# A DLRM interaction tower: pair products written with a stride of four and packed by way of DRAM

## The chip, the cores and the metric

The kernel runs on one core of one Trainium2 chip. The metric is the device time of one execution in microseconds. Besides TensorE (PE), VectorE (DVE), ScalarE (ACT) and GpSimd (POOL), SyncE (SP) issues DMAs.

## What is computed

For each of 2048 samples, one row of 128 floats is taken from each of 27 tables by id (the tables have 1,000 to 125,000 rows). All 351 dot products of different rows, and 16 dense inputs, pass through a tower 367-512-256-1. Everything is fp32.

```python
e = jnp.stack([tbl_0[ids[:, 0]], ..., tbl_26[ids[:, 26]]], axis=1)      # [2048, 27, 128]
z = jnp.einsum('bfd,bgd->bfg', e, e)[:, tril_i, tril_j]                  # f > g, 351 of them
h = jnp.concatenate([z, dense_ctx], axis=1)
h = jnp.maximum(h @ W_top1 + b_top1, 0.0)
h = jnp.maximum(h @ W_top2 + b_top2, 0.0)
y = h @ W_top3
```

## The kernel before

The batch goes in 8 chunks of 256 samples, two tiles of 128 each. Chunks 1 to 6 are a hardware loop; chunk 0 and chunk 7 are written out. Each engine follows the same list of steps (STEPS_0, STEPS, STEPS_LAST), so the order of the work is written out by hand.

- **select i** (lines 338, 340): the nine smallest tables stay in SBUF, split into a high and a low part of fp32r. DVE makes one-hot columns from the ids (line 580), in 18 sets a chunk with a ring of three, and TensorE multiplies them with the table blocks (6 tables of 8 blocks and 3 of 10; two records a block) into `ps_s`. ACT copies the result to `feats`.
- **turn0 i, turn1 i** (line 350): the other 18 features are gathered by POOL with indirect DMAs (line 303), 36 a chunk. TensorE transposes them, four to a bank, and ACT copies them to `feats` (line 495) and then stages ids for the next gather.
- **product** (line 366): `feats` holds 32 slots a sample, 27 used. One matmul takes four samples: 123 stationary columns (sample, feature), 104 moving ones (sample, 26 features). Only the four diagonal blocks of 27x26 count. A group is 8 matmuls into two banks of `ps_g`, and there are two such pairs, so a group waits for the copies of the last but one. ACT copies samples 0 and 1 of each four and DVE 2 and 3 (lines 495 and 489), 27x208 each, to `blocks`. fp32 matmuls stand as two records in the profile.
- **pack** (lines 248 to 253): 14 DMAs on SP's queue bring `dense_t` and the runs of pairs from `blocks` to `packed`, from SBUF to SBUF, where the 380 rows of the contraction lie in 3 parts of up to 128.
- **layer1, layer2, layer3** (lines 381, 390, 398) of the chunk before run between the steps of this one. Their outputs `ps_m` are the second halves of the two `ps_s` banks, so layer 1 waits for ACT's copies of the selections and the next selection for ACT's ReLU.
- For the last chunk packing goes tile by tile, shared by SP (line 282) and POOL (line 317), and **last1, last2, last3** (lines 418, 431, 438) finish each tile.

SP's queue holds, per chunk: the ids for the next chunk (line 243, three DMAs, each behind the one-hot sets that free its part), the dense load (248), the packing.

Of the kernel before, what the change touches and what calls it, by code (L numbers as in the profile page):

```python
# [83 lines left out]
PRODUCTS_1 = [("product", 4), ("product", 5), ("product", 6), ("product", 7)]  # L84
# [23 lines left out]
def packing():  # L108

    runs, left = [], list(range(0, NF - 1, 2))
    for c in range(KC):
        room = size = P if c < KC - 1 else DENSE_AT
        for g in list(left):
            if 2 * (NF - 1 - g) <= room:
                runs.append((g, NF - 1 - g, c, size - room))
                room -= 2 * (NF - 1 - g)
                left.remove(g)
    assert not left  # L120
    return runs


RUNS = packing()
POOL_RUNS = [run for n, run in enumerate(RUNS) if n % 8 in (1, 4, 7)]
SYNC_RUNS = [run for run in RUNS if run not in POOL_RUNS]
REPACK = 16 * (len(RUNS) + 1)
# [6 lines left out]
def dlrm_program(nc, ids_gathered, ids_selected, tables, dense_t, w1, b1, w2, b2, w3, y):  # L134
    with ExitStack() as ctx:
# [20 lines left out]
        feats = sb("feats", [P, CHUNK, SLOT])  # L156
        blocks = sb("blocks", [P, NF - 1, CHUNK])
# [528 lines left out]
```

## Time and profile before

| | |
|---|---|
| median of 3 runs | 451.9 us (451.25 to 453.89) |
| the profiled execution, and its span | 451.35 us, 449.2 us |
| PE busy, share of the span | 384.5 us, 86% |
| DVE, ACT, POOL busy | 273.5, 215.2, 285.0 us |
| granted TensorE clock, mean | 0.996 |

An execution's time is 2.15 us more than the span from its first to its last instruction. Busy time of TensorE holds modelled ends of pipelined matmuls, so the distance between starts tells more than a duration. L366 is line 366; a group of instructions names what it writes and reads.

### The profile page before, as it was taken

To read this page: it belongs to the slowest core of one execution; us is meant where nothing else is said; L and a number is where in the kernel's file an instruction comes from. 1 tells how busy PE (TensorE), PEld (TensorE's weight loads), DVE (VectorE), ACT (ScalarE), POOL (GpSimd) and SP (SyncE) were. 2 spreads that over 40 slices of the span, in tenths; PEclk is the share of its full clock that TensorE was granted. 3 is DMA by queue.
4 is the path that set the end of the run, shared out by engine and by line. 5 is a ranking of instruction groups with operands and counts; after the bars stand their busy time and mean duration, and the time that the engine had idled before them with its cause. 6 is when DMAs were issued, how large, how long until landed. Compare 5 with 4: busy or idle time off the path is not lost.

```text
span 449.2 us, 8403 instructions
## 1 busy us (share of the span) xinstructions
PE 384.5 (86%) x2984; PEld 363.8 (81%) x2984; DVE 273.5 (61%) x310; ACT 215.2 (48%) x406; POOL 285.0 (63%) x313
## 2 busy tenths in 40 slices
PE   0055888998999899998999899998999899998896
PEld 0054888987999789987999789987999789987795
DVE  1089858961789328971789328971789328961441
ACT  2036656653456435653456435653456435653451
POOL 6778777777777777777766777377746777000040
PEclk9999999999999999999999999999999999999999
DMA  2599972379223852335222432267122631100010
GB/s 72 145 253 243 200 124 69 83 76 142 54 62 80 118 91 53 81 77 140 53 64 70 125 81 53 53 79 137 52 52 67 128 80 53 41 6 1 1 28 8
DMA packets 26519, 38.09 MB, mean 85 GB/s; under 512 B 7304, under 2 KB 20348, under 8 KB 26505
## 3 DMA queue, kind: packets, MB, share of 16 engines
q1 hardware_dynamic: 16969, 18.86, 24.1%
q0 software_dynamic: 9536, 19.04, 16.3%
q8 instruction: 9, 0.15, 0.1%
q14 instruction: 5, 0.04, 0.0%
HBM read 34.89 MB, written 0.01 MB: 78 GB/s over the span
## 4 chain that ended last, share of the span: by engine, by line
PE 69%; DVE 8%; issue 6%; ACT 6%; SPq 5%; DMA 5%; DVEq 0%
PE ps_g L366 18%; PE ps_s L338 16%; PE ps_s L340 15%; PE ps_s L381 9%; PE ps_s L390 5%; DMA table_raw<-tbl_dram 5%; DVE blocks L489 4%; SPq L259 4%; PE ps_t L350 4%; ACT feats L495 3%; DVE one_hot L580 3%; ACT h L532 1%; PE ps_s L398 1%; SPq L282 1%; DVE table_lo L634 1%
## 5 line engine op out<-in xcount | busy, mean ns | idle before, releaser
L303 POOL DMA_INDIRECT gathered<-tbl_dram,ids_now x288 | 277.9, 965 | 102.7 <-issue 83.5
L580 DVE TENSOR_TENSOR one_hot<-ids_rep,ps_r 125x1280 fp32r<-125x1280 int32 (+1 forms) x144 | 179.6, 1302 | 28.7 <-PE ps_s L340 27.9
L338 PE MATMUL ps_s<-one_hot,table_hi 125*128 125x256 f32 x624 | 158.7, 293 | 37.1 <-DVE one_hot L580 28.2
L338 PEld LDWEIGHTS ps_s<-one_hot,table_hi 125*128 125x128 f32 x624 | 120.1, 192 | 41.1 <-issue 38.6
L340 PE MATMUL ps_s<-one_hot,table_lo 125*128 125x256 f32 x624 | 152.8, 283 | 0.0
L489 DVE COPY blocks<-ps_g 27x208 f32<-27x208 f32 x128 | 73.9, 577 | 95.0 <-PE ps_g L366 93.4
L366 PE MATMUL ps_g<-feats 128*123 128x104 f32 x1024 | 117.6, 272 | 12.3 <-ACT feats L495 7.5
L366 PEld LDWEIGHTS ps_g<-feats 128*123 128x123 f32 x1024 | 113.5, 188 | 16.5 <-issue 12.4
L340 PEld LDWEIGHTS ps_s<-one_hot,table_lo 125*128 125x128 f32 x624 | 120.2, 193 | 0.0
L495 ACT ACTIVATE blocks<-ps_g 27x208 f32<-27x208 f32 x128 | 74.8, 584 | 84.7 <-PE ps_g L366 83.9
L495 ACT ACTIVATE feats<-ps_t 128x512 f32<-128x512 f32 (+1 forms) x80 | 82.3, 1029 | 1.2 <-PE ps_t L350 1.1
L495 ACT ACTIVATE feats<-ps_s 128x256 f32<-128x256 f32 x72 | 45.4, 631 | 74.6 <-PE ps_s L340 74.6
L350 PE MATMUL ps_t<-ident,gathered 128*128 128x128 f32 x288 | 45.2, 275 | 6.0 <-ACT feats L495 5.9
L381 PE MATMUL ps_s<-packed,w_sb 128*128 128x256 f32 x168 | 39.9, 386 | 4.8 <-ACT feats L495 4.8
L350 PEld LDWEIGHTS ps_t<-ident,gathered 128*128 128x128 f32 x288 | 34.2, 142 | 8.2 <-issue 7.0
L381 PEld LDWEIGHTS ps_s<-packed,w_sb 128*128 128x128 f32 x168 | 30.7, 189 | 11.7 <-issue 4.0
L317 POOL DMA_DIRECT2D packed_last<-blocks x10 | 5.6, 605 | 49.8 <-ACT blocks L495 49.8
L532 ACT ACTIVATE h<-ps_s,b_sb 128x256 f32<-128x256 f32 x28 | 11.7, 470 | 29.8 <-PE ps_s L381 29.8
L390 PE MATMUL ps_s<-h,w_sb 128*128 128x256 f32 x112 | 25.5, 381 | 0.0
L634 DVE TENSOR_TENSOR table_lo<-table_raw,table_hi 125x1024 fp32r<-125x1024 f32 (+1 forms) x9 | 11.7, 1303 | 21.8 <-ACT table_hi L495 21.8
L495 ACT ACTIVATE table_hi<-table_raw 125x1024 fp32r<-125x1024 f32 (+1 forms) x9 | 10.2, 1131 | 30.0 <-DMA table_raw<-tbl_dram 30.0
L390 PEld LDWEIGHTS ps_s<-h,w_sb 128*128 128x128 f32 x112 | 20.8, 190 | 2.5
(30 smaller groups left out, 67.5 us busy)
## 6 DMA issues: line engine op xcount, KB each, us to landing
ids_rep<-ids_selected_dram SPq DMA_DIRECT2D x24, 384.0 KB, 7.8
gathered<-tbl_dram,ids_now POOLq DMA_INDIRECT x288, 3.5
table_raw<-tbl_dram SPq DMA_DIRECT2D x6, 448.0 KB
table_raw<-tbl_dram SPq DMA_DIRECT2D x3, 560.0 KB
w_sb<-w_dram SPq DMA_DIRECT2D x2, 256.0 KB
w_sb<-w_dram SPq DMA_DIRECT2D x1, 512.0 KB
packed<-blocks SPq DMA_DIRECT2D x7, 52.0 KB
packed<-blocks SPq DMA_DIRECT2D x7, 48.0 KB
```

The source lines that it names most:

```text
L259: sp.dma_start(raw_table(i)[p0:p1, :], tables[f].rearrange("(p b) d -> p (b d)", p=RP)[p0:p1, :]).then_inc(raw_loaded[i], 16)
L303: pool.indirect_dma_start(gathered[:, j, s, :], None, tables[GATHERED[s]], bass.IndirectOffsetOnAxis(ids_now[:, j, s:s + 1], 0),).then_inc ...
L338: pe.matmul(ps_s[:, i % 2, 0:CHUNK], table_hi[:, rows, :], picks, start=(first + b == 0), stop=False)
L340: mm = pe.matmul(ps_s[:, i % 2, 0:CHUNK], table_lo[:, rows, :], picks, start=False, stop=(first + b == BLOCKS[i] - 1))
L350: mm = pe.transpose(ps_t[:, s, :], gathered[:, j, first + s, :], ident[:])
L366: mm = pe.matmul(out, four.rearrange("p s f -> p (s f)")[:, 0:MS], four[:, :, 0:NF - 1], start=True, stop=True)
L381: mm = pe.matmul(ps_m[n], w1_sb[0:kk, c, out * P:(out + 1) * P], packed[0:kk, c, :], start=(c == 0), stop=(c == KC - 1))
L390: mm = pe.matmul(ps_m[n], w2_sb[:, c, n * P:(n + 1) * P], h1[:, c, :], start=(c == 0), stop=(c == N1 - 1))
L489: last = copy(dst, src)
L495: return act.activation(dst, src, ACT.Copy)
L532: act.activation(h1[:, out, :], ps_m[n], ACT.Relu, bias=b1_sb[:, out:out + 1]).then_inc(h1_made, 1)
L580: dve.tensor_tensor(one_hot[:, at % SET_RING, 0:n * CHUNK].rearrange("p (b s) -> p b s", b=n), ids_rep[0:RP, i, :].unsqueeze(1).broadcast_ ...
```

## The change

`feats` holds 27 slots a sample, so a product has 108 stationary columns (4 samples by 27) and 104 moving ones. Four matmuls share one bank: matmul `u` writes columns u, u + 4, u + 8, ..., so that the bank holds [104 entries][4 quads]. A bank (416 columns, all 108 partitions) is copied by one instruction, even banks by ACT and odd ones by DVE, to `z` in SBUF, where it lands in runs of four floats; all 108x104 entries are kept, also those off the diagonal blocks, but only the diagonal ones are stored. `ps_g` is a ring of three banks and `ps_m` has a bank of its own. There are 16 product steps a chunk.

Packing: four stores (one for each sample of a quad, 27 partitions by 26x64 floats) bring `z` to DRAM; SP waits for them, and then 12 loads (three parts by four samples, up to 117 partitions of 64 floats, from 9 runs of 13x64 floats in DRAM) and one for the rest fill `packed`; `dense_t` comes in two parts. Samples stand in another order in a chunk; the dense inputs and the output are reordered to match. In the last chunk SP does all of tile 0 and half of tile 1, POOL the other half. Layer 1's first half moves ahead of select 6, its second half to behind turn1 0, layer 2 to behind turn1 3, layer 3 to behind the tenth product; the third one-hot set of the next chunk comes behind the last copy.

```diff
-SLOT = 32
+
 QUAD = 4
-MS = SLOT * (QUAD - 1) + NF
-GROUP = 32
-GROUPS = TILE // GROUP
+NQ = CHUNK // QUAD
+NQ_TILE = TILE // QUAD
+MS = QUAD * NF
+NG1 = NF - 1
+BANK_QUADS = 4
+BANKS = NQ // BANK_QUADS
+BANKS_TILE = BANKS // TILES
+G_RING = 3
 NT = -(-NG // 4)
 PAIRS = NF * (NF - 1) // 2
-PACKED = PAIRS + NF // 2
+
+
+SPAN = 13
 DENSE = 16
 H1, H2 = 512, 256
 N1, N2 = H1 // P, H2 // P
-CONTRACT = PACKED + DENSE
-KC = -(-CONTRACT // P)
-DENSE_AT = PACKED % P
+
+KPARTS = [(0, 9), (9, 18), (18, 26)]
+KC = len(KPARTS)
+DENSE_ROWS = [(0, 11), (11, 16), (16, 16)]
+REST = KC - 1
...
+ONE_HOT_AFTER = [3, 9, 15]
+assert len(ONE_HOT_AFTER) == AHEAD
+
+LAST_BY_SYNC = [(0, 1, 2, 3), (0, 1)]
+LAST_BY_POOL = [(), (2, 3)]
...
 STEPS = [("select", 0), ("select", 1), ("turn0", 0), ("select", 2), ("turn0", 1), ("select", 3), ("turn0", 2),
-         ("select", 4), ("turn0", 3), ("select", 5), ("turn0", 4), ("select", 6), ("turn1", 0), ("layer1", 0),
-         ("turn1", 1), ("select", 7), ("turn1", 2), ("layer1", 1), ("turn1", 3), ("select", 8), ("turn1", 4),
-         ("product", 0), ("layer2", 0), ("product", 1), ("product", 2), ("layer3", 0), ("product", 3)] + PRODUCTS_1
-
-STEPS_LAST = [("select", 0), ("select", 1), ("turn0", 0), ("select", 2), ("turn0", 1), ("select", 3), ("turn0", 2),
-              ("select", 4), ("turn0", 3), ("select", 5), ("turn0", 4), ("select", 6), ("turn1", 0), ("layer1", 0),
-              ("turn1", 1), ("select", 7), ("turn1", 2), ("layer1", 1), ("select", 8), ("turn1", 3),
-              ("product", 0), ("layer2", 0), ("product", 1), ("product", 2), ("layer3", 0), ("product", 3),
-              ("turn1", 4)] + PRODUCTS_1 + [
+         ("select", 4), ("turn0", 3), ("select", 5), ("turn0", 4), ("layer1", 0), ("select", 6), ("turn1", 0),
+         ("layer1", 1), ("turn1", 1), ("select", 7), ("turn1", 2), ("select", 8), ("turn1", 3), ("layer2", 0),
+         ("turn1", 4)] + PRODUCTS[0:10] + [("layer3", 0)] + PRODUCTS[10:]
+
+STEPS_LAST = STEPS[:-BANKS - 2] + PRODUCTS[0:6] + [("layer3", 0)] + PRODUCTS[6:8] + [("turn1", 4)] + PRODUCTS[8:] + [
               ("last1", 0), ("last2", 0), ("last3", 0), ("last1", 1), ("last2", 1), ("last3", 1)]
...
-        feats = sb("feats", [P, CHUNK, SLOT])
-        blocks = sb("blocks", [P, NF - 1, CHUNK])
+        feats = sb("feats", [P, CHUNK, NF])
+        z = sb("z", [P, QUAD * NG1 * NQ])
...
-        ps_g = ps("ps_g", [P, 2, 2, 512])
-
-        ps_m = [ps_s[:, n, CHUNK:2 * CHUNK] for n in range(2)]
-        assert sum(BLOCKS) <= 512 and 2 * CHUNK == 512
-
-
-
-        ps_last1 = [[ps_t[:, n, :] for n in range(N1)], [ps_g[:, n // 2, n % 2, 0:TILE] for n in range(N1)]]
+        ps_g = ps("ps_g", [P, G_RING, 512])
+        ps_m = ps("ps_m", [P, 2, CHUNK])
...
+        def store_z(eng, to, of, s, done):
+
+            eng.dma_start(to[s].rearrange("(f g) u -> f g u", g=NG1), of[s * NF:(s + 1) * NF, s]).then_inc(done, 16)
+
+        def load_dense(eng, to, cols, at, c, done):
+
+            d0, d1 = DENSE_ROWS[c]
+            n = KROWS[c] - (d1 - d0)
+            eng.dma_start(to[n:KROWS[c], c, cols], dense_t[d0:d1, at]).then_inc(done, 16)
+
+        def load_spans(eng, to, at, of, c, s, done):
+
+            r0, r1 = KPARTS[c]
+            nu = of.shape[2]
+            spans = of[s, NF * r0:NF * r1, :].rearrange("(r e) u -> r e u", e=NF)[:, 0:SPAN]
+            eng.dma_start(to[0:SPAN * (r1 - r0), c, at + s * nu:at + (s + 1) * nu], spans).then_inc(done, 16)
+
+        def load_rest(eng, to, cols, of, done):
+
+            eng.dma_start(to[KROWS[REST] - SPAN:KROWS[REST], REST, cols],
+                          of[:, SPAN:2 * SPAN, :].rearrange("s a u -> a s u")).then_inc(done, 16)
...
             def pack(k):
                 at_least(sp, l1_made, 2 * k)
-                sp.dma_start(packed[DENSE_AT:DENSE_AT + DENSE, KC - 1, :],
-                             dense_t[:, bass.ds(k * CHUNK, CHUNK)]).then_inc(packed_ready, 16)
-                sp.wait_ge(blocks_by_act, TILES * GROUPS * (k + 1))
-                sp.wait_ge(blocks_by_dve, TILES * GROUPS * (k + 1))
-                for run in RUNS:
-                    sp.dma_start(*pack_run(packed, run, slice(0, CHUNK))).then_inc(packed_ready, 16)
+                for c in range(KC):
+                    if c != REST:
+                        load_dense(sp, packed, slice(0, CHUNK), bass.ds(k * CHUNK, CHUNK), c, packed_ready)
+                sp.wait_ge(z_by_act, BANKS // 2 * (k + 1))
+                sp.wait_ge(z_by_dve, BANKS // 2 * (k + 1))
+                for s in range(QUAD):
+                    store_z(sp, z_dram, z_whole, s, z_stored)
+                sp.wait_ge(z_stored, 16 * QUAD * (k + 1))
+                for c in range(KC):
+                    for s in range(QUAD):
+                        load_spans(sp, packed, 0, z_dram, c, s, packed_ready)
+                load_rest(sp, packed, slice(0, CHUNK), z_dram, packed_ready)
...
+                for c in range(KC):
+                    if c != REST:
+                        load_dense(sp, packed_last, cols, slice(last * CHUNK + j * TILE, last * CHUNK + (j + 1) * TILE),
+                                   c, last_ready[j][c])
+                sp.wait_ge(z_by_act, BANKS // 2 * last + BANKS_TILE // 2 * (j + 1))
+                sp.wait_ge(z_by_dve, BANKS // 2 * last + BANKS_TILE // 2 * (j + 1))
+                for s in LAST_BY_SYNC[j]:
+                    store_z(sp, z_last[j], z_half[j], s, z_last_stored[j])
+                sp.wait_ge(z_last_stored[j], 16 * len(LAST_BY_SYNC[j]))
+                for c in range(KC):
+                    for s in LAST_BY_SYNC[j]:
+                        load_spans(sp, packed_last, j * TILE, z_last[j], c, s, last_ready[j][c])
+                if LAST_BY_POOL[j]:
+                    sp.wait_ge(z_last_by_pool[j], 16 * len(LAST_BY_POOL[j]))
+                load_rest(sp, packed_last, cols, z_last[j], last_ready[j][REST])
...
+                if LAST_BY_POOL[j]:
+                    pool.wait_ge(z_by_act, BANKS // 2 * (CHUNKS - 1) + BANKS_TILE // 2 * (j + 1))
+                    pool.wait_ge(z_by_dve, BANKS // 2 * (CHUNKS - 1) + BANKS_TILE // 2 * (j + 1))
+                    for s in LAST_BY_POOL[j]:
+                        store_z(pool, z_last[j], z_half[j], s, z_last_by_pool[j])
+                    pool.wait_ge(z_last_by_pool[j], 16 * len(LAST_BY_POOL[j]))
+                    for c in range(KC):
+                        for s in LAST_BY_POOL[j]:
+                            load_spans(pool, packed_last, j * TILE, z_last[j], c, s, last_by_pool[j][c])
...
-                for u in range(GROUP // QUAD):
-                    s0 = j * TILE + q * GROUP + u * QUAD
+                if n >= G_RING:
+                    before = BANKS // 2 * k + (n - G_RING) // 2 + 1
+                    pe.wait_ge(z_by_act if (n - G_RING) % 2 == 0 else z_by_dve, before)
+                elif n == 0:
+                    at_least(pe, z_by_act, BANKS // 2 * k)
+                    at_least(pe, z_by_dve, BANKS // 2 * k)
+                for u in range(BANK_QUADS):
+                    s0 = (n * BANK_QUADS + u) * QUAD
                     four = feats[:, s0:s0 + QUAD, :]
-                    out = ps_g[0:MS, n % 2, u // 4, (u % 4) * QUAD * (NF - 1):(u % 4 + 1) * QUAD * (NF - 1)]
-                    mm = pe.matmul(out, four.rearrange("p s f -> p (s f)")[:, 0:MS], four[:, :, 0:NF - 1],
-                                   start=True, stop=True)
+                    out = ps_g[0:MS, n % G_RING, 0:BANK_QUADS * QUAD * NG1].rearrange(
+                        "p (a u) -> p a u", u=BANK_QUADS)[:, :, u]
+                    mm = pe.matmul(out, four.rearrange("p s f -> p (s f)"), four[:, :, 1:NF], start=True, stop=True)
                 mm.then_inc(products_made, 1)
...
+        def copy_z(eng, copy, k, n, done):
+
+            if n < 2:
+                at_least(eng, z_stored, 16 * QUAD * k)
+            eng.wait_ge(products_made, BANKS * k + n + 1)
+            if isinstance(k, int) and k == CHUNKS - 1:
+                to, u0 = z_half[n // BANKS_TILE], n % BANKS_TILE * BANK_QUADS
+            else:
+                to, u0 = z_whole, n * BANK_QUADS
+            src = ps_g[0:MS, n % G_RING, 0:BANK_QUADS * QUAD * NG1].rearrange("p (a u) -> p a u", u=BANK_QUADS)
+            copy(to[0:MS, :, :, u0:u0 + BANK_QUADS].rearrange("p s g u -> p (s g) u"), src).then_inc(done, 1)
...
+                        if more and i in ONE_HOT_AFTER:
+                            make_one_hot(k + 1, ONE_HOT_AFTER.index(i))
```

## Rows read from the trace of the kernel before

**Rows 1.** Page: busy us by engine, share of the span, instructions.

```profile
PE 384.5 (86%) x2984; PEld 363.8 (81%) x2984; DVE 273.5 (61%) x310; ACT 215.2 (48%) x406; POOL 285.0 (63%) x313
```

**Rows 2.** Windows: length, busy us of PE, PEld, DVE, ACT, POOL, clock, DMA share, GB/s.

```profile
133.80:184.30 50.50, 47.28 (x370) 44.72 (x369) 32.45 (x38) 25.25 (x49) 38.22 (x41) 1.00 0.45 83
```

**Rows 3.** Chain in order of time: start us, us, line, records.

```profile
62.95 3.65 PE ps_g L366 x32
...
72.23 7.12 PE ps_g L366 x64
...
112.38 3.48 PE ps_s L390 x16
115.85 3.42 PE ps_g L366 x32
119.28 0.82 PE ps_s L398 x8
...
126.30 3.65 PE ps_g L366 x32
133.76 0.44 PE ps_t L350 x4
...
146.55 2.85 PE ps_s L381 x12
...
378.92 3.66 PE ps_g L366 x32
...
426.51 7.14 PE ps_g L366 x64
...
440.78 1.88 DMA packed_last<-blocks
```

**Rows 4.** Waits in four chunks, 133 to 335: us in total, times, longest.

```profile
PE ps_s L338 <- ACT h L532: 4.5, 8, 0.6
PE ps_g L366 <- ACT feats L495: 2.6, 4, 0.7
PE ps_g L366 <- DVE blocks L489: 2.6, 4, 0.6
```

**Rows 5.** Groups by line: shapes, count, busy us, mean ns of one, idle before.

```profile
L489 DVE COPY blocks<-ps_g 27x208 f32<-27x208 f32 x128 | 73.9, 577 | 95.0 <-PE ps_g L366 93.4
...
L590 DVE TENSOR_SCALAR h<-ps_s,b_sb 128x256 f32<-128x256 f32 x14 | 6.1, 479 | 16.1 <-PE ps_s L390 16.1
...
L600 DVE TENSOR_SCALAR ids_rep<-ps_s,b_sb 128x128 f32<-128x128 f32 x4 | 1.2, 346 | 9.5 <-PE ps_s L431 9.5
```

**Rows 6.** Timeline of SP's queue, steady: start us, us, line.

```profile
131.34 10.99 SPq L253 DMA_DIRECT2D packed<-blocks  x13
```

**Rows 7.** Lines 253 and 259: ns of one DMA issue min/median/max, first and last start.

```profile
L253 SPq DMA_DIRECT2D packed<-blocks x13: 622/792/912, 131.3 to 141.6; - x13
...
L259 SPq DMA_DIRECT2D table_raw<-tbl_dram x18: 350/484/3132, 2.8 to 22.0; - x18
```

**Rows 8.** DMA issues: KB each, median us from issue to landing.

```profile
ids_rep<-ids_selected_dram SPq DMA_DIRECT2D x24, 384.0 KB, 7.8
...
y_dram<-y_sb SPq DMA_DIRECT2D x1, 8.0 KB, 1.4
```

**Rows 9.** Timeline of TensorE about its first long idle time: start us, us, line.

```profile
38.52 0.28 PE L340 MATMUL ps_s<-one_hot,table_lo 125*128 125x256 f32 x1
...
39.22 0.28 PE L340 MATMUL ps_s<-one_hot,table_lo 125*128 125x256 f32 x1
43.87 1.09 PE L350 MATMUL ps_t<-ident,gathered 128*128 128x128 f32 x4 [4.37 <-ACT feats L495]
```

**Rows 10.** Timeline of POOL, one of a chunk's 36 gathers.

```profile
150.12 0.94 POOL L303 DMA_INDIRECT gathered<-tbl_dram,ids_now  x1 [0.30 <-issue]
```

**Rows 11.** Windows in chunk 0, columns as in rows 2.

```profile
30.00:41.00 11.00, 8.64 (x57) 8.10 (x56) 11.00 (x11) 5.76 (x7) 9.01 (x7) 1.00 1.04 252
44.00:47.00 3.00, 3.00 (x15) 3.00 (x16) 0.03 (x1) 2.40 (x4) 2.39 (x3) 0.50 1.02 198
```

More of the change, by code:

```diff
@@ L105, with entries @@
 assert N1 + N2 <= N_SELECTED and N1 == 4
[L108 to L127, printed above, removed]
+def entries(c):
+    r0, r1 = KPARTS[c]
+    return [NF * r + e for r in range(r0, r1) for e in range(SPAN)] + [SPAN + e for e in range(SPAN) if c == REST]
+assert sorted(tuple(sorted((a // NG1, a % NG1 + 1))) for c in range(KC) for a in entries(c)) == [
+    (f, g) for f in range(NF) for g in range(f + 1, NF)]
+PACKS = 16 * sum(READS)
+ONE_HOT_AFTER = [3, 9, 15]
+assert len(ONE_HOT_AFTER) == AHEAD
+LAST_BY_SYNC = [(0, 1, 2, 3), (0, 1)]
+LAST_BY_POOL = [(), (2, 3)]
 def steps(k):
@@ L379, in layer1, with layer2 @@
                     for c in range(KC):
-                        kk = min(P, CONTRACT - c * P)
-                        mm = pe.matmul(ps_m[n], w1_sb[0:kk, c, out * P:(out + 1) * P],
-                                       packed[0:kk, c, :], start=(c == 0), stop=(c == KC - 1))
+                        mm = pe.matmul(ps_m[:, n, :], w1_sb[0:KROWS[c], c, out * P:(out + 1) * P],
+                                       packed[0:KROWS[c], c, :], start=(c == 0), stop=(c == KC - 1))
                 mm.then_inc(l1_made, 1)
-            def layer2(m, k, selects):
-                pe.wait_ge(selected_copied, N_SELECTED * k + selects)
+            def layer2(m):
                 pe.wait_ge(h1_made, N1 * (m + 1))
@@ L442, in turn_of_loop @@
             def turn_of_loop(k):
-                selects = halves = 0
                 for kind, i in steps(k):
                     if kind == "select":
-                        select(k, i, halves)
-                        selects += 1
+                        select(k, i)
                     if kind == "turn0":
@@ L453, in turn_of_loop @@
                     if kind == "product":
-                        product(k, i // GROUPS, i % GROUPS)
+                        product(k, i)
                     if kind == "layer1":
-                        layer1(k - 1, i, selects)
-                        halves += 1
+                        layer1(k - 1, i)
                     if kind == "layer2":
-                        layer2(k - 1, k, selects)
+                        layer2(k - 1)
                     if kind == "layer3":
@@ L552, in turn_of_loop @@
                     if kind == "product":
-                        copy_blocks(act, copy, k, i, (0, 1), blocks_by_act)
+                        if i % 2 == 0:
+                            copy_z(act, copy, k, i, z_by_act)
                     if kind == "layer1":
@@ L655 @@
     x = {name: np.asarray(a) for name, a in inputs.items()}
-    w1 = np.zeros((CONTRACT, H1), x["W_top1"].dtype)
-    for first, n, c, p in RUNS:
-        for row, (f, g) in enumerate((f, g) for f in range(first + 1, NF) for g in (first, first + 1)):
-            if f != g:
-                w1[c * P + p + row] = x["W_top1"][tril_row(f, g)]
-    w1[PACKED:] = x["W_top1"][PAIRS:]
+    w1 = np.zeros((KC, P, H1), x["W_top1"].dtype)
+    for c in range(KC):
+        for row, a in enumerate(entries(c)):
+            w1[c, row] = x["W_top1"][tril_row(a // NG1, a % NG1 + 1)]
+        d0, d1 = DENSE_ROWS[c]
+        if d1 > d0:
+            w1[c, KROWS[c] - (d1 - d0):KROWS[c]] = x["W_top1"][PAIRS + d0:PAIRS + d1]
+    order = np.arange(BATCH)
+    whole = BATCH - CHUNK
+    order[:whole] = order[:whole].reshape(-1, NQ, QUAD).transpose(0, 2, 1).reshape(-1)
+    order[whole:] = order[whole:].reshape(-1, NQ_TILE, QUAD).transpose(0, 2, 1).reshape(-1)
     laid = {
@@ L684 @@
     done = run_bass_kernel_spmd(nc, [arrays], core_ids=[0])
-    return done.results[0]["y_dram"].T.reshape(BATCH, 1)
+    out = np.empty((BATCH, 1), done.results[0]["y_dram"].dtype)
+    out[order] = done.results[0]["y_dram"].T.reshape(BATCH, 1)
+    return out
```

121 lines of the change are left out of this document (51 added, 70 removed).

## The prediction

> **What bounds the kernel now.** I read the page's busy times first [rows 1]: TensorE is busy for 86% of the span, nothing else for more than 63%. The window of one loop turn [rows 2] shows the same of the steady state: 47.28 of 50.50 us. The product stage ends at 129.96 and, five turns later, at 382.58 [rows 3], so a chunk takes (382.58 - 129.96) / 5 = 50.5 us. The waits of four chunks [rows 4] tell what TensorE stands for: 4.5 us for a selection behind layer 1, whose outputs share two banks with the selections, and 2.6 + 2.6 us around the products: 9.7 us, 2.4 us a chunk. So there is little idle time to win, and a shorter instruction stream on TensorE shortens the chunk, as long as nothing else comes late.
>
> What could come late is packing. The 13 packing DMAs start at 131.34 and occupy SP's queue for 10.99 us [rows 6]; the last is issued at 141.6 [rows 7]. A DMA of this kind landed 1.88 us after its issue began [rows 3]. So `packed` is ready at about 143.5, which is T + 13.5 if T is the end of the products (129.96). Layer 1 reads it at 146.55 [rows 3], T + 16.6. The slack is 3.1 us. I count the new chunk in this way: from T to `packed`, and from there to the next T.
>
> **TensorE's own work, part by part.** fp32 matmuls are two records each. A select record costs (39.22 - 38.52) / 6 = 0.117 us [rows 9], a transpose 0.44 / 4 = 0.11, a record of layer 2 3.48 / 16 = 0.217, of layer 3 0.82 / 8 = 0.103, a product 3.42 / 32 = 0.107 [rows 3]. Layer 3 streams one column and layer 2 streams 256, both with 128 stationary columns: 0.103 is the price of loading 128 stationary columns, and streaming costs 0.217 / 256 = 0.00085 a column. A new product loads 108 and streams 104: between 0.088 (streaming) and 0.107 (as now). I take 0.096, since loading 123 cost 0.107; 128 records a chunk then take 12.3 us for 13.7.
>
> The stride of four at the output has no row: no matmul here writes PSUM with a stride. Its bounds are no cost and a doubling of streaming, 2 x 0.088 = 0.176 a record. I take no cost: an fp32 record already spends two cycles a column (0.00085 us at 2.4 GHz, the clock granted in [rows 2]), where a select record writes a column every 0.117 / 256 = 0.00046 us, so an fp32 record writes at half the rate the bank is shown to take. The Trainium skill (PSUM — Partial Sum Buffer, Specifications (TRN2)) says that cachelines there are 8 bytes and any non-contiguous access pattern slows matmuls significantly; no row here can test it, and it is a rival below.
>
> **The copies** go from 27x208 (577 ns on DVE [rows 5], two a group on each engine) to 108x416, one a bank. DVE took 346 ns for 128 columns and 479 for 256 [rows 5], 1.04 ns a column: 0.65 us for 416 if runs of four floats cost nothing, 1.15 if they cost as now (2 x 577). I take 0.65. Either is under the 1.5 us in which an engine's next bank comes, so with three banks in the ring the stalls of [rows 4] go. ONE_HOT_AFTER puts the third one-hot set behind the last copy; it is ready at about T + 2.5, while TensorE wants it 0.6 us earlier: +0.6. Nothing is left of the waits on shared banks, since layer 1 and 2 get their own.
>
> **To layer 1.** It now comes after selects 0 to 5 (six tables of 8 blocks, 96 records) and 18 transposes: -0.2 (TensorE starts before its last product has drained) + 11.2 + 2.0 + 0.6 = T + 13.6. From there to the next T: 60 select records 7.0, 18 transposes 2.0, layer 1 with 24 records 5.2, layer 2 3.5, layer 3 0.8, products 12.3, restarts 0.4: 31.2 us. Without a wait a chunk would be 44.8 us. GpSimd's gathers take 0.94 and a pause of 0.30, 1.25 us from start to start [rows 10], and there are 36: 45.0 us, a floor just above it.
>
> **Packing by way of DRAM.** It replaces 13 copies by 4 stores, a wait, 12 span loads and one for the rest, all on SP's queue.
> - First store at T + 0.85: now 1.38 (131.34 - 129.96), less two copies of 0.58, plus 0.65.
> - Stores: a small store landed 1.4 us after issue [rows 8]; 702 rows of 1 KB are 719 KB, and the 16 DMA engines together moved 252 GB/s at their fullest [rows 11]: 2.85 us at least. The slowest row is the ids' load, 384 KB in 7.8 us [rows 8], (7.8 - 1.4) x 719 / 393 = 11.7 us. I take 5.0, near the fast end, since a row of a store is 6.6 KB long and a DMA of 27 rows can't load 16 engines evenly. Together 6.4 (4.2 to 13).
> - 12 loads: 10.99 / 13 = 0.845 each as [rows 6], since they too have more rows on one side than on the other (117 partitions of 256 bytes from 9 runs of 3,328), like the present ones; matched shapes cost 0.35 to 0.48 [rows 7]. I take 0.845, so 10.1 us (5.2 at 0.43). After the last, the rest lands 1.9 us from its issue.
> - Sum: 0.85 + 6.4 + 0.1 + 10.1 + 1.9 = T + 19.3.
>
> That is 5.7 us behind TensorE's T + 13.6, and 5.8 us behind the present packing. The chunk is 19.3 + 31.2 = 50.5 us: what TensorE saves (2.4 of these waits, 1.4 of products, the rest in smaller waits and restarts) is waited away before layer 1. DVE, far ahead by then, costs nothing there. Seven turns: 0.
>
> By the Trainium skill (DMA: Bandwidth & Descriptors, on why a DMA increments its semaphore by 16) a DMA runs on the largest number of engines, up to 16, that divides both sides' slowest dimension: 9 here. By that a store stage moves 719 / 9 = 80 KB per engine, at 252 / 16 GB/s 5.1 us, about what I took.
>
> **Chunk 0.** Products run from 62.95 to 79.35 [rows 3], 16.4 us with turns and stalls; now 12.3 + 0.7 of turns + 0.4: -3.0.
>
> **The end.** The last products end at 433.65 and the span 15.5 us later [rows 3]; the last load lands 9.0 after them (440.78 + 1.88 = 442.66) and 6.5 follow. SP now does all of tile 0 and half of tile 1. Bank 7 is done 6.4 before T, first store T - 5.55, landed + 3.9 (1.4 + half of 5.0), 12 loads 10.1: T + 8.5. Rest and two dense loads 1.3; two stores landing 2.7; six loads 5.1; the rest's landing 1.9: T + 19.5, then 6.5: 26.0 for 15.5, +10.5. GpSimd's share of tile 1 (two stores and six loads of 0.6 to 0.85 each, landings of 2.7 and 1.9) is ready by T + 13 and hides. TensorE idles 8 us before `last1`: after 4.4 us of idling at 43.87 the clock was granted at 0.50 for 3 us, that is 1.2 GHz, in which 15 records took 3.00 us, 0.20 each for 0.117 [rows 9, 11]; half of some 3.2 us, +1.6. In the steady chunks, with an idle time of 5.7, the same may come (0 to +1.6, so 0 to +11); I take 0, since before that one fall TensorE had gaps and here it works without any.
>
> **Sum**, on the profiled execution (451.35 us, a span of 449.2; the runs' median is 451.9): 451.35 - 3.0 + 0 + 10.5 + 1.6 = 460.5 us.
>
> **Rivals.**
> - **Packing is in time.** If loads issue like matched shapes (0.43) and stores run at 252 GB/s, `packed` is ready at T + 0.85 + 4.2 + 0.1 + 5.2 + 1.9 = 12.3, before 13.6; the chunk falls to the gathers' 45.1 us: 7 x -5.4 = -37.8, the end +1.3, so 412 us. Halfway (loads 0.6, store 6.4) it is ready at 16.5, a chunk takes 47.7, and the time is about 437. For it: nothing shows DRAM as a source at the dear price. Against: the shape, not the memory, is what divides the cheap rows from the dear ones. 33%.
> - **The strided output is slow.** At 0.176 a record, 128 x 0.08 = 10.2 us a chunk, 8 chunks: 82 us, so 540; half of that gives 500. It decides from 0.01 us a record, 10 us in all. Against: the half rate above. 12%.
> - **The shorter stationary operand saves nothing** (loading isn't the limit): +1.4 x 8 = 471.5. Within the forecast's range.
> - **Forecast**, late packing: 55%, own range 448 to 476 (stores 2 us faster or slower over 8 uses, the clock, the last rival).
>
> **How the numbers follow.** About 0.5% (2.3 us) is what a measurement here can tell from no change. The first rival and the forecast's low tail give 0.36 faster, 0.07 within, and 0.57 slower with the second rival. For 8 in 10 the range takes the first rival from 414 on and leaves out the second: 414 to 477.
>
> **What would show it.** Right: SP's span loads near 0.85 us each, TensorE idle some 5 us before layer 1 in each chunk, released by a DMA; products every 0.096 us; a last load landing near T + 19. Wrong: loads at 0.4 us (412 to 437), product records over 0.107 us, POOL without pauses as the bound, or stores that take 10 us (then 480 and more).

## The result, and the profile after

| | kernel before | changed kernel |
|---|---|---|
| median of 4 runs | 451.99 us (451.25 to 453.89) | 461.51 us (458.9 to 463.49) |
| profiled execution: span | 449.2 us | 457.1 us |
| mean granted clock of TensorE | 0.996 | 0.948 |

The changed kernel takes 1.0201 times as long (95% interval 1.0138 to 1.0263): it is slower, though whether by 2% can't be told. The forecast was 460.5 us; the profiled execution took 458.9. That the total is so close is luck: below, large terms turn out to have been missed in opposite directions.

The page of the changed kernel, busy times, the granted clock in its 40 slices and the shares of the chain (they stand against [rows 1]):

```profile
PE 380.9 (83%) x2984; PEld 362.8 (79%) x2984; DVE 233.7 (51%) x245; ACT 186.2 (41%) x342; POOL 285.2 (62%) x311
...
PEclk9998899979998999979997999999998999989979
...
PE 54%; SPq 17%; DMA 14%; POOL 8%; issue 5%; DVE 1%; ACT 0%; POOLq 0%
```

VectorE and ScalarE have lost 40 and 29 us of work and nobody gains by it. The clock's strip has a dip in nearly every chunk. 31% of the chain that ends last is now SP's queue and DMAs (17% and 14%).

The groups of the page that the change touches (columns as in [rows 5]):

```profile
L410 PE MATMUL ps_g<-feats 128*108 128x104 f32 x1024 | 100.7, 259 | 1.2 <-ACT feats L530 1.2
...
L530 ACT ACTIVATE feats<-ps_t 128x512 f32<-128x512 f32 (+1 forms) x80 | 92.5, 1156 | 17.2 <-PE ps_t L390 17.2
...
L422 PE MATMUL ps_m<-packed,w_sb 128*128 128x256 f32 (+1 forms) x168 | 52.5, 476 | 29.7 <-DMA packed<-z_dram 29.7
...
L525 DVE COPY z<-ps_g 108x416 f32<-108x416 f32 x64 | 37.8, 590 | 54.7 <-PE ps_g L410 53.8
L530 ACT ACTIVATE z<-ps_g 108x416 f32<-108x416 f32 x64 | 33.1, 517 | 64.4 <-PE ps_g L410 63.8
```

Products no longer wait for their copies (1.2 us of idle time in the whole run, for [rows 4]'s 5.2 in four chunks). A copy of 416 columns costs 590 ns on VectorE, hardly more than the 577 of a copy of 208 had. The idle time has moved to layer 1: 29.7 us ahead of line 422, released by the loads from `z_dram`. The waits of TensorE say how it is spread, seven times in seven chunks (us in total, times, longest; against [rows 4]):

```profile
PE ps_m L422 <- DMA packed<-z_dram: 29.7, 7, 4.9
...
PE ps_t L458 <- DMA packed_last<-z_last: 6.6, 3, 2.8
```

One turn in the chain of the changed kernel, in order of time (start us, us, what; against [rows 3]):

```profile
114.72 7.59 PE ps_g L410 x80
122.31 0.81 PE ps_m L438 x8
123.12 4.66 PE ps_g L410 x48
...
127.80 0.60 DVE z L525
...
129.87 4.42 DMA z_dram<-z
...
134.30 0.84 SPq L251
...
143.50 1.78 DMA packed<-z_dram
...
145.32 5.06 PE ps_m L422 x11
```

The chain no longer stays on TensorE. It leaves it at T = 127.78, goes through a copy, the stores, the wait for them, twelve loads and the landing of the last, and is back at 145.32, T + 17.5. A product record is 4.66 / 48 = 0.097 or 7.59 / 80 = 0.095 us.

The same on SP's queue (start us, us, line; against [rows 6]):

```profile
128.48 2.22 SPq L238 DMA_DIRECT2D z_dram<-z  x4
134.30 9.16 SPq L251 DMA_DIRECT2D packed<-z_dram  x12
143.50 0.48 SPq L255 DMA_DIRECT2D packed<-z_dram  x1
```

And what follows the wait, by windows (columns as in [rows 2]; one whole turn, the low stretch behind its wait, then the one turn without such a stretch):

```profile
131.60:182.90 51.30, 47.33 (x371) 44.97 (x370) 27.74 (x30) 21.68 (x41) 38.80 (x42) 0.93 0.45 97
...
144.00:150.80 6.80, 5.48 (x13) 4.40 (x14) 0.00 (x0) 0.00 (x0) 5.28 (x6) 0.50 0.44 85
...
299.45:347.85 48.40, 44.61 (x368) 42.99 (x368) 27.71 (x29) 21.68 (x41) 33.93 (x37) 1.00 0.37 95
```

TensorE idled from about 141.5, the granted clock fell to 0.50, that is 1.2 GHz, at 144.0, while it still stood, and came back to 2.4 GHz at 150.8. The timeline shows the price: the same twelve records of layer 1 behind a wait with a fall, and behind the one without (start us, us; in brackets the idle time before):

```profile
145.32 5.49 PE L422 MATMUL ps_m<-packed,w_sb 128*128 128x256 f32 x12 [3.79 <-DMA packed<-z_dram]
...
299.45 2.87 PE L422 MATMUL ps_m<-packed,w_sb 128*128 128x256 f32 x12 [3.63 <-DMA packed<-z_dram]
```

5.49 - 2.87 = 2.6 us lost, on two waits of nearly one length. The same twelve records in all seven turns, from the chain:

```profile
94.00 5.49 PE ps_m L422 x12
...
145.32 5.49 PE ps_m L422 x12
...
196.80 5.42 PE ps_m L422 x12
...
248.95 4.95 PE ps_m L422 x12
...
299.45 2.87 PE ps_m L422 x12
...
349.09 4.39 PE ps_m L422 x12
...
399.37 4.55 PE ps_m L422 x12
```

So six of the seven steady waits had a fall, but not all of one price: 1.5 to 2.6 us, 33.2 - 7 x 2.87 = 13.1 us in all. A turn with a fall took 51.2 to 52.2 us, the one without 48.4.

**The account.** T falls at 75.6, 127.8, 179.0, 230.4, 282.1, 330.5, 381.6 and 433.1 us. Against before: chunk 0 is 3.7 us shorter (T 75.6 for 79.35), the seven turns take 357.5 us for 354.3, +3.2, and from the last T to the end it is 24.0 us for 15.5, +8.5. Together -3.7 + 3.2 + 8.5 = +8.0; the spans differ by 457.1 - 449.2 = 7.9.

### The profile page after: what moved, and what is told of

It reads as the page before. It is cut to its first block, busy times and chain, and to the rows that moved or that the text cites. A ratio compares the mean times of both kernels' runs of the same rounds, so it can differ in the third digit from the quotient of the medians.

```text
span 457.1 us, 8252 instructions
## 1 busy us (share of the span) xinstructions
PE 380.9 (83%) x2984; PEld 362.8 (79%) x2984; DVE 233.7 (51%) x245; ACT 186.2 (41%) x342; POOL 285.2 (62%) x311
## 3 DMA queue, kind: packets, MB, share of 16 engines
q0 software_dynamic: 9472, 19.16, 15.5%
## 4 chain that ended last, share of the span: by engine, by line
PE 54%; SPq 17%; DMA 14%; POOL 8%; issue 5%; DVE 1%; ACT 0%; POOLq 0%
PE ps_g L410 20%; SPq L251 15%; PE ps_m L422 11%; POOL gathered L342 8%; DMA z_dram<-z 7%; PE ps_s L378 5%; PE ps_s L380 5%; PE ps_m L430 5%; PE ps_t L390 3%; DMA gathered<-tbl_dram,ids_now 3%; DMA packed<-z_dram 3%; SPq L238 2%; PE ps_m L438 1%; DVE z L525 1%; PE ps_t L458 1%
## 5 line engine op out<-in xcount | busy, mean ns | idle before, releaser
L410 PE MATMUL ps_g<-feats 128*108 128x104 f32 x1024 | 100.7, 259 | 1.2 <-ACT feats L530 1.2
L410 PEld LDWEIGHTS ps_g<-feats 128*108 128x108 f32 x1024 | 98.9, 175 | 1.7 <-ACT feats L530 1.0
L530 ACT ACTIVATE feats<-ps_t 128x512 f32<-128x512 f32 (+1 forms) x80 | 92.5, 1156 | 17.2 <-PE ps_t L390 17.2
L422 PE MATMUL ps_m<-packed,w_sb 128*128 128x256 f32 (+1 forms) x168 | 52.5, 476 | 29.7 <-DMA packed<-z_dram 29.7
L422 PEld LDWEIGHTS ps_m<-packed,w_sb 128*128 128x128 f32 (+1 forms) x168 | 39.5, 243 | 38.6 <-DMA packed<-z_dram 31.4
L525 DVE COPY z<-ps_g 108x416 f32<-108x416 f32 x64 | 37.8, 590 | 54.7 <-PE ps_g L410 53.8
L530 ACT ACTIVATE z<-ps_g 108x416 f32<-108x416 f32 x64 | 33.1, 517 | 64.4 <-PE ps_g L410 63.8
L390 PE MATMUL ps_t<-ident,gathered 128*128 128x128 f32 x288 | 45.7, 277 | 5.6 <-ACT feats L530 4.9
L567 ACT ACTIVATE h<-ps_m,b_sb 128x256 f32<-128x256 f32 x28 | 11.7, 470 | 65.5 <-PE ps_m L422 65.5
L430 PE MATMUL ps_m<-h,w_sb 128*128 128x256 f32 x112 | 25.3, 379 | 0.0
L430 PEld LDWEIGHTS ps_m<-h,w_sb 128*128 128x128 f32 x112 | 20.7, 190 | 2.5
```

The lines of the kernel that those rows point to most:

```text
L390: mm = pe.transpose(ps_t[:, s, :], gathered[:, j, first + s, :], ident[:])
L410: mm = pe.matmul(out, four.rearrange("p s f -> p (s f)"), four[:, :, 1:NF], start=True, stop=True)
L422: mm = pe.matmul(ps_m[:, n, :], w1_sb[0:KROWS[c], c, out * P:(out + 1) * P], packed[0:KROWS[c], c, :], start=(c == 0), stop=(c == KC - 1))
L430: mm = pe.matmul(ps_m[:, n, :], w2_sb[:, c, n * P:(n + 1) * P], h1[:, c, :], start=(c == 0), stop=(c == N1 - 1))
L525: copy(to[0:MS, :, :, u0:u0 + BANK_QUADS].rearrange("p s g u -> p (s g) u"), src).then_inc(done, 1)
L530: return act.activation(dst, src, ACT.Copy)
```

## The experiments

Kernels were compared with the kernel before on the same chip: its median was 453.65 us beside the first four and 454.21 beside the last four. "Ratio" is always to that; the changed kernel's is 1.0201. The theory: TensorE's stream is as short as forecast (some 45 us a chunk), and SP's path by way of DRAM, 17.4 to 18.6 us from T to `packed`, costs 3.6 to 4.9 us of waiting a turn and, behind it, up to 2.6 us by a halved clock. Rivals: the strided output costs TensorE or the copies something; the wait is the whole price and the clock none, so that layer 1 is slow by the DMAs beside it; not the loads' shape but DRAM makes an issue dear.

**Experiment 1: the bank written contiguously** (TensorE's output has stride one, and the copy, which read the bank in order, reads with a stride of 104 floats).

```diff
-                        "p (a u) -> p a u", u=BANK_QUADS)[:, :, u]
+                        "p (u a) -> p u a", u=BANK_QUADS)[:, u, :]
...
-            src = ps_g[...].rearrange("p (a u) -> p a u", u=BANK_QUADS)
+            src = ps_g[...].rearrange("p (u a) -> p a u", u=BANK_QUADS)
```

> One part undone: each product matmul writes 104 neighbouring columns, and the copy of a bank reads with a stride of 104 floats instead. Theory (the stride costs TensorE nothing, because a product record is paced by loading 108 stationary columns): records stay at 0.095 us, only the copies get longer (517 and 590 ns to 600 to 1,000), so the stores start 0.1 to 0.4 us later and the time is 461 to 465 us. Rival (the stride slows TensorE): records fall towards 0.088 us, the product stage of 12.2 us shrinks by up to 0.9 us a chunk and the time is 454 to 460.

463.42 us (460.33 to 465.84), ratio 1.0224 (1.0157 to 1.0292). Its groups:

```profile
L410 PE MATMUL ps_g<-feats 128*108 128x104 f32 x1024 | 100.7, 259 | 1.2 <-ACT feats L530 1.2
...
L525 DVE COPY z<-ps_g 108x416 f32<-108x416 f32 x64 | 37.8, 591 | 53.6 <-PE ps_g L410 53.5
L530 ACT ACTIVATE z<-ps_g 108x416 f32<-108x416 f32 x64 | 33.1, 517 | 64.4 <-PE ps_g L410 63.8
```

All three are those of the changed kernel to 1 ns. Its product records follow each other as before, 80 in 7.59 us. So the rival of the strided output falls, and my own expectation that the copies would become longer with a strided source falls too: TensorE doesn't pay for its stride of four floats, nor do the copies for one of 104. What a stride would do to records that are shorter than 0.095 us, no run shows. The point in which this change differs from one with a contiguous bank is worth nothing here, either way.

**Experiment 2: layer 1 later** (the order of the steps alone, in the last chunk too: layer 1's first half goes behind select 7, its second behind turn1 2, and layer 2 behind product 1, so that TensorE wants `packed` later; packing is unchanged).

```diff
-STEPS = [("select", 0), ("select", 1), ("turn0", 0), ("select", 2), ("turn0", 1), ("select", 3), ("turn0", 2),
-         ("select", 4), ("turn0", 3), ("select", 5), ("turn0", 4), ("layer1", 0), ("select", 6), ("turn1", 0),
-         ("layer1", 1), ("turn1", 1), ("select", 7), ("turn1", 2), ("select", 8), ("turn1", 3), ("layer2", 0),
-         ("turn1", 4)] + PRODUCTS[0:10] + [("layer3", 0)] + PRODUCTS[10:]
...
+FRONT = [("select", 0), ("select", 1), ("turn0", 0), ("select", 2), ("turn0", 1), ("select", 3), ("turn0", 2),
+         ("select", 4), ("turn0", 3), ("select", 5), ("turn0", 4), ("select", 6), ("turn1", 0), ("select", 7),
+         ("layer1", 0), ("turn1", 1), ("select", 8), ("turn1", 2), ("layer1", 1), ("turn1", 3)] + PRODUCTS[0:2] + [
+         ("layer2", 0)]
+STEPS = FRONT + [("turn1", 4)] + PRODUCTS[2:10] + [("layer3", 0)] + PRODUCTS[10:]
```

> Nothing of the packing changes; layer 1 is moved behind select 7, where TensorE arrives at T + 18.6, after packed is ready (T + 17.5). Layer 2 goes between products 1 and 2, turn1 4 behind it. Theory (the wait for packed and the clock's fall after it hold the changed kernel up): no wait before layer 1, no fall of the clock in the steady chunks, a chunk of 45.0 to 45.8 us for 51.0, and 75.6 + 7 x 45.3 + 26 = 419 us (415 to 424). Rival (the time is lost elsewhere, the wait only hides it, or packing gets later when TensorE doesn't wait): 440 us or more.

425.53 us (424.7 to 428.73), ratio 0.9361 (0.9304 to 0.9418). The window of one turn, and two of chunk 1:

```profile
226.00:270.65 44.65, 44.48 (x371) 43.02 (x370) 27.54 (x30) 21.66 (x41) 33.68 (x37) 1.00 0.53 102
```

```profile
105.00:110.00 5.00, 0.00 (x0) 0.00 (x0) 0.00 (x0) 0.78 (x2) 3.78 (x5) 0.81 1.00 94
110.00:115.00 5.00, 1.65 (x9) 1.66 (x10) 0.00 (x0) 0.51 (x1) 3.78 (x5) 0.50 0.83 201
```

From the second turn on a chunk takes 44.65 to 45.7 us, TensorE is busy for 44.48 of 44.65, the waits for `packed` come to 1.0 us in all and the clock stays at 1.00. Moving these steps gives back the whole loss of the steady state. What kept it from the expected 419 is chunk 1 (56.9 us): there TensorE waited 8.4 us for gathered rows, and the clock was at 0.50 behind that wait (110 to 115). The three loads of `ids_rep` had been issued within 2.48 us at 94.56, the 16 DMA engines were then busy throughout (share 1.00) while they moved 94 GB/s, and the gathers that GpSimd had issued in time landed late. That these loads held the gathers up is argued, not shown, and no other order of them was tried.

**Experiment 3: the wait filled with work** (nine matmuls on constants, whose result is overwritten, ahead of the wait; the time of `packed` stays as it is, and TensorE stands less).

```diff
                 if half == 0:
-                    pe.wait_ge(packed_ready, PACKS * (m + 1))
                     pe.wait_ge(y_made, 1 + m)
+                    for _ in range(9):
+                        pe.matmul(ps_m[:, 0, :], w2_sb[:, 0, 0:P], w1_sb[:, 0, 0:CHUNK], start=True, stop=True)
+                    pe.wait_ge(packed_ready, PACKS * (m + 1))
```

> Before the wait for packed, TensorE runs 9 more matmuls of 256 columns into its own bank (18 records of 0.217 us, 3.9 us), whose results are overwritten; the idle time of 4.0 us is filled and packing is unchanged. Theory (the price is in part the clock: half speed for 6.8 us after the idle time costs 2.9 us a chunk): the clock stays at full speed in the steady chunks, layer 1's first 12 records take 2.6 us again, 6 x 2.9 = 17 us less, 444 us (441 to 448). Rival (layer 1 is slow after the wait because of the DMAs that run beside it, not the clock): 12 records still take 5.5 us, 461 us or a little more.

450.5 us (447.33 to 455.29, ten runs), ratio 0.9911 (0.9869 to 0.9953). More work on TensorE, 126 records, and 1.0201 - 0.9911 = 0.029 of the time less, 13 us (11.0 by the medians, 7.3 by the spans of the two profiled executions, 457.1 and 449.8). Its group of layer 1, the twelve records of one turn, and the one stretch of low clock left in the steady turns:

```profile
L424 PE MATMUL ps_m<-packed,w_sb 128*128 128x256 f32 (+1 forms) x168 | 41.0, 394 | 7.8 <-DMA packed<-z_dram 7.8
```

```profile
143.91 2.87 PE L424 MATMUL ps_m<-packed,w_sb 128*128 128x256 f32 x12 [0.78 <-DMA packed<-z_dram]
```

```profile
245.80:249.20 3.40, 3.40 (x11) 2.69 (x9) 0.00 (x0) 0.00 (x0) 2.48 (x4) 0.50 0.40 80
```

A record of layer 1 is 394 ns long for 476, 11.5 us less in all, and the twelve behind the wait take 2.87 us with the same DMAs beside them. The rival that the clock costs nothing falls: `packed` comes no earlier here, even later (18.9 us after T on the mean of six turns, for 18.0), and the time is back below that of before. I expected 17 us, by 6 x 2.9, more than the 13.1 that the falls had cost; one chunk still had a fall (T to T 52.1 us there, 49.4 to 50.5 in the others), and the remaining waits show that the fillers didn't quite reach `packed`.

**Experiment 4: loads of matched shape** (each span load reads as many rows, but consecutive ones, so that both sides have the same shape; layer 1 is computed from partly other rows than the reference's, and so its output isn't the reference's).

```diff
-            spans = of[s, NF * r0:NF * r1, :].rearrange("(r e) u -> r e u", e=NF)[:, 0:SPAN]
+            spans = of[s, NF * r0:NF * r0 + SPAN * (r1 - r0), :]
```

> The 12 span loads read as many rows and bytes from the same DRAM tensor, but neighbouring rows, so that both sides of the DMA have the same shape (117 rows of 256 bytes) instead of 9 runs against 117 partitions. The rows are partly others than the reference's. Theory (the unequal shape is what makes an issue on SP's queue take 0.74 to 0.84 us): 0.35 to 0.40 us each, 12 loads in 5 us for 9.2, packed ready at T + 13.3, no wait, a chunk of 45.3 us and, with the end shorter by some 6 us, 413 us (408 to 422). Rival (the price is DRAM as the source, or the 117 rows): still 0.74 us each and 461 us.

415.85 us (414.66 to 422.16), ratio 0.9137 (0.9065 to 0.9208). SP's queue in one turn:

```profile
175.72 4.93 SPq L251 DMA_DIRECT2D packed<-z_dram  x12
```

Twelve issues in 4.93 us, 0.41 each, for 9.16, 0.76 each. Source tensor, destination, bytes and count are those of the changed kernel, so the price doesn't lie in DRAM but in how the source is cut: 9 separate runs of 13 rows against 117 partitions. Unequal shapes and separate runs go together in this edit, and it doesn't tell them apart. The waits for `packed` are down to 1.6 us in all, the clock of the steady turns stays up: turns of 44.9 to 46.4 us. This is the forecast's rival "packing is in time" made real, and its 412 us were 3.9 off.

**Experiment 5: the end shared** (both tiles of the last chunk divided between SP and GpSimd).

```diff
-LAST_BY_SYNC = [(0, 1, 2, 3), (0, 1)]
-LAST_BY_POOL = [(), (2, 3)]
+LAST_BY_SYNC = [(0, 1), (0, 1)]
+LAST_BY_POOL = [(2, 3), (2, 3)]
```

> One size changed: in the last chunk POOL takes half of the stores and span loads of tile 0 too (it took none there), SP the other half. Theory (the end is SP's queue: 18 span loads and two store legs in a row): 6 loads less on SP, 6 x 0.78 = 4.7 us, so 456 to 458 us. Rival (the end is TensorE at half speed, or the landing): 461 as the changed kernel.

454.92 us (452.59 to 461.77, ten runs), ratio 1.0006 (0.9964 to 1.0048), about 9 us less than the changed kernel. Its window from the last T to the end:

```profile
434.10:451.40 17.30, 11.42 (x88) 10.41 (x88) 2.13 (x7) 2.28 (x8) 5.55 (x10) 1.00 0.18 38
```

17.3 us for 24.0, and at 1.00, where the changed kernel's end had 0.86. The steady turns are unchanged (32.0 us of waits for `packed`). So sharing it is worth nearly 7 us by the profiles, for the 4.7 expected. By my estimate from the busy time, up to 2 of them are the clock: in the changed kernel's low stretch at the end, from 437.55 to 444.37, TensorE was busy for 4.25 us.

**Experiment 6: the four samples side by side in DRAM** (`z_dram` laid out as rows by samples by quads: one load of 1,024 bytes a row takes the place of four of 256; SP alone does the last chunk).

```diff
-        z_dram = nc.dram_tensor("z_dram", (QUAD, NF * NG1, NQ), F32, kind="Internal").ap()
+        z_dram = nc.dram_tensor("z_dram", (NF * NG1, QUAD, NQ), F32, kind="Internal").ap()
...
-            eng.dma_start(to[s].rearrange("(f g) u -> f g u", g=NG1), of[s * NF:(s + 1) * NF, s]).then_inc(done, 16)
+            eng.dma_start(to[:, s, :].rearrange("(f g) u -> f g u", g=NG1),
+                          of[s * NF:(s + 1) * NF, s]).then_inc(done, 16)
...
-            spans = of[s, NF * r0:NF * r1, :].rearrange("(r e) u -> r e u", e=NF)[:, 0:SPAN]
-            eng.dma_start(to[0:SPAN * (r1 - r0), c, at + s * nu:at + (s + 1) * nu], spans).then_inc(done, 16)
+            n = QUAD * of.shape[2]
+            spans = of[NF * r0:NF * r1].rearrange("(r e) s u -> r e (s u)", e=NF)[:, 0:SPAN]
+            eng.dma_start(to[0:SPAN * (r1 - r0), c, at:at + n], spans).then_inc(done, 16)
...
-                    for s in range(QUAD):
-                        load_spans(sp, packed, 0, z_dram, c, s, packed_ready)
+                    load_spans(sp, packed, 0, z_dram, c, 0, packed_ready)
```

> The tensor in DRAM lies as [entry][sample of the quad][quad], not [sample][entry][quad]: a load of a part takes 117 rows of 1 KB, so 3 loads do what 12 did; the 4 stores write 702 runs of 256 bytes each in place of 27 of 6.6 KB. In the last chunk SP does both tiles alone. Theory (the count of issues is the price): stores some 7 us, loads 3 x 0.84 and 0.5, packed ready at T + 12 to 13, no wait before layer 1, a chunk of 45.3 us, the end 9 us shorter: 410 us (404 to 416). Rival (runs of 256 bytes into DRAM are dear, 50 ns each on 9 DMA engines, so the stores take 16 us): packed ready at T + 22, 475 us or more.

421.05 us (419.46 to 422.33), ratio 0.9266 (0.9211 to 0.9322). SP's queue in one turn, and the landings in the chain:

```profile
123.32 4.81 SPq L238 DMA_DIRECT2D z_dram<-z  x4
131.76 2.28 SPq L251 DMA_DIRECT2D packed<-z_dram  x3
```

```profile
126.31 5.44 DMA z_dram<-z
...
134.08 4.12 DMA packed<-z_dram
```

Three loads in 2.28 us for twelve in 9.16. But the stores pay part of it back: each is now cut into rows of 256 bytes, 702 of them, and four issues take 4.81 us for 2.22, so the store leg is 8.4 us (123.32 to 131.74) for 5.8. The last landing takes 4.1 us for 1.8. `packed` is ready at T + 15.6 in this turn, and small waits are left (5.0 us in six). The three issues took 0.76 us each, as those of the changed kernel, though each moves four times the bytes, so the bytes don't make the price. I had expected 410. The turns take 44.5 to 48.3 us, 321.9 in all where I had 7 x 45.3 = 317.1, and from the last T to the end it is 19.6 us where I had 15: these two are the miss, about half each.

**Experiment 7: both, side by side and layer 1 later.** The edits of experiments 2 and 6 together.

> Both: samples side by side in DRAM, and layer 1 behind select 7 as in the run with layer 1 later. Theory (once packing is early, the place of layer 1 doesn't matter, and layer 1 behind the selections lets the three loads of ids run at once into the gathers, which cost 8.8 us once in chunk 1): 76 + 7 x 44.7 + 8 + 15 + 2 = 414 us, no better than with the samples side by side alone. Rival (TensorE's order is the limit, and the later place is better by 0.5 us a chunk): 405 to 408.

416.96 us (415.85 to 417.37), ratio 0.9161 (0.911 to 0.9213). One turn, and the row of layer 1:

```profile
216.10:260.75 44.65, 44.48 (x370) 42.97 (x370) 27.53 (x30) 21.56 (x41) 33.95 (x36) 1.00 0.51 104
```

```profile
L420 PE MATMUL ps_m<-packed,w_sb 128*128 128x256 f32 (+1 forms) x168 | 41.1, 395 | 0.0
```

No wait for `packed` at all, and five turns of 44.65 us; chunk 1 takes 50.9, with a wait of 3.2 us for gathered rows and a low clock behind it. My theory that the later place is worth nothing once packing is early missed: this is 4 us faster than experiment 6, where I had expected it 4 us slower (414 for 410). This version beats both kernels: 8.4% under the kernel before, and what bounds its steady turns now is TensorE's own stream; 0.17 us of a turn are left.

**Experiment 8: experiment 6 with the one-hot sets made earlier** (behind the copies of banks 3, 7 and 11).

```diff
-ONE_HOT_AFTER = [3, 9, 15]
+ONE_HOT_AFTER = [3, 7, 11]
```

> Samples side by side in DRAM, and the next chunk's one-hot sets made behind products 3, 7 and 11, not 3, 9 and 15. Theory (TensorE waits 0.35 us a chunk for the third set as long as nothing else is later): 2.5 us less than with the samples side by side alone, 407. Rival (gathers on GpSimd are the bound at 44.9 us a chunk and hide it): no difference.

420.7 us (419.1 to 421.29), ratio 0.9253 (0.9203 to 0.9304), no difference from experiment 6 that can be told, where I had expected 407. Its waits:

```profile
PE ps_m L420 <- DMA packed<-z_dram: 8.5, 7, 2.2
```

5.0 us of waiting for `packed` have become 8.5. The 0.3 us that TensorE gains behind the products it spends ahead of layer 1, since `packed` counts from T and not from when TensorE arrives.

## Why the prediction came out as it did

The forecast (late packing) is what happened, and its time was 1.6 us above the profiled execution's. But one step of it failed, its cost was hidden by other terms that were sized too large, and that the two nearly cancelled is luck.

**The step that failed** is "in the steady chunks [...] the same may come (0 to +1.6, so 0 to +11); I take 0, since before that one fall TensorE had gaps and here it works without any". The clock did fall, in six of seven steady waits, though TensorE had worked up to each with no gap over 0.4 us. It cost 13.1 us on layer 1's records in all, past the end of my bounds too: I had halved a stretch of about 3.2 us, as in [rows 11], and the stretches here were 6.8 us long in four turns. Experiment 3 confirms the size from the other side: with one fall left, the records of layer 1 are busy for 11.5 us less (52.5 and 41.0). The row that I had, a fall about an idle time of 4.4 us [rows 9, 11], was evidence for a fall in a wait of like length; I reasoned it away with a condition that no row supported.

**What hid it** is the packing, each leg of which I took a little too long. From T in the turn shown: first store +0.70 (I said 0.85), store leg 134.28 - 128.48 = 5.8 (6.4), twelve loads 9.2 (10.1), last landing 1.8 (1.9): T + 17.5 for T + 19.3. Over the seven turns it was T + 18.0 on the mean, 126.1 us for 7 x 19.3 = 135.1: 9 less. From `packed` to the next T they took 231.4 us for 7 x 31.2 = 218.4: 13 more, the clock's. That leaves 4 on the forecast's 353.5, which is the +3.2 against before that I had put at 0. The rest of a turn is right: from `packed` to the next T it is 330.48 - 299.45 = 31.0 us in the turn with full clock, for 31.2. An issue of a span load is 0.76 us where the row I took it from had 0.845; that I took the dear price was right (experiment 4), and why these are a tenth cheaper than the packing of before is open.

**TensorE's part** held. Product records: 0.095 to 0.097 for 0.096. The way to it, a price by the stationary columns loaded, is not shown: by my own rows 123 of them took 0.107 and 128 only 0.103. The strided output costs nothing, as I argued from the half rate of an fp32 record; experiment 1 shows that it costs nothing, though not that this is why. By the Trainium skill (PSUM — Partial Sum Buffer, Specifications (TRN2)) any non-contiguous pattern there slows matmuls significantly; the records of the two kernels, 259 ns long and 0.095 apart in both, don't agree, and here the measurement decides. TensorE reached layer 1 at T + 13.8 (145.32 - 3.79 = 141.53), I said 13.6. The gain without a wait, a chunk of 44.8 us, is the 44.65 of experiments 2 and 7. The gathers' 45.0 us, which I called a floor, don't hold TensorE back in those turns; they had run ahead of it.

**The copies**: 0.59 and 0.52 us for 0.65; the ring of three banks took away the stalls, as said.

**The stores**: 5.0 us for the data and 1.4 for a landing, against 5.8 together. By the Trainium skill (DMA: Bandwidth & Descriptors, on why a DMA increments its semaphore by 16) a store of 27 rows runs on 9 engines; the trace agrees: from 128.4 to 134.3, while the four stores ran, the hardware queue moved 144 packets, 36 more than their 108 rows, 9 for each store.

**Chunk 0**: -3.7 for -3.0.

**The end** was the second step that missed: +8.5 for +12.1. The path was another than I had written. The chain of the changed kernel there:

```profile
438.86 2.02 DMA packed_last<-z_last
...
440.92 4.14 PE ps_t L458 x20
...
445.60 2.08 PE ps_s L471 x16
...
451.76 1.96 PE ps_s L471 x16
```

I had tile 1's rest land at T + 19.5 with 6.5 us behind it. It is tile 0's landing at 440.88, T + 7.8, that ends last: from there TensorE does both tiles, 16.2 us, and tile 1's loads (issued by 447.65, T + 14.6) come while it still works on tile 0. It did so partly at 1.2 GHz (437.55 to 444.37), which I had priced at +1.6; by its busy time of 4.25 us in that stretch it cost about 2.

**The rivals.** "Packing is in time" didn't come by itself, but experiments 4 and 7 show it real: 415.85 and 416.96 us for the 412 worked out. "The strided output is slow" fell by experiment 1. "The shorter stationary operand saves nothing" fell by the records of 0.095 for 0.107, though which part of the change shortened them was not tested by itself.

**Open** is what decides whether a wait gets a fall: one of 3.63 us had none, one of 3.79 had one, and in experiment 3 one of 1.85 us had a fall and another of 1.85 none. Open too is the share of chunk 1's 8.4-us wait in experiment 2 that belongs to the order of the `ids_rep` loads.

## What to carry to other kernels

When work leaves the busiest engine, write down the time at which its next input lands, and place the consumer in the engine's order behind that time: here moving layer 1 by three steps, and layer 2 with it, was worth 36 us (461.5 to 425.5), where the change without it lost 9.5. Price a wait of TensorE as idle time and the halved clock behind it, up to 2.6 us on top of some 4 here. And before cutting a rearrangement into many DMAs, look at the shapes of the two sides: an issue cost 0.41 us where both were 117 rows in order and 0.76 where one was 9 separate runs, and twelve of them stood in a row on the path.

## What the runs showed of the hardware

- A stride in a PSUM bank was free on both sides: for fp32 product matmuls that write with one of four floats (0.095 us a record with it and without) and for copies of 416 columns that read with one of 104 (517 ns on ScalarE with it and without, 591 for 590 on VectorE).
- ScalarE's copies into `feats` became slower though their shape is the same: 1156 ns for 1029 on `ps_t`, and 691 for 631 on `ps_s`. These are the rows of before:

```profile
L495 ACT ACTIVATE feats<-ps_t 128x512 f32<-128x512 f32 (+1 forms) x80 | 82.3, 1029 | 1.2 <-PE ps_t L350 1.1
L495 ACT ACTIVATE feats<-ps_s 128x256 f32<-128x256 f32 x72 | 45.4, 631 | 74.6 <-PE ps_s L340 74.6
```

  What differs is the distance between samples, 27 floats for 32. But ScalarE's copies of ids, which don't touch `feats`, became slower too (241 ns for 218), so the cause is open. It lay beside idle time (ScalarE is busy for 41%), and it was not tested by itself.
- Waits of 3.6 to 4.9 us on TensorE were followed by a halved clock in six of seven cases, and its low stretches there were 3.4 or 6.8 us long.
- A store's issue took 0.31 us (median of 28) with rows of 6,656 bytes on both sides, and 1.03 us when the same bytes were cut into 702 rows in DRAM (experiment 6).
- A span load's issue out of separate runs took 0.74 us (median) with rows of 256 bytes and 0.75 with rows of 1,024 (experiment 6); from rows in order it took 0.38 (experiment 4).
